# Four consecutive tokens per partition in the first pass of a state-space and attention block

## The chip, the cores and the metric

The kernel runs on one core of a Trainium2 chip. The metric is the device time of one execution in microseconds (us), lower is better. Beside it there is the profile of one execution.

## The reference

The input u holds 16 sequences of 512 tokens of 128 values. Cut to what matters:

```
xn  = layernorm(u)                                   # over the 128 values of a token
y   = C( scan( B( rmsnorm(xn) * norm_w ) ) ) + D     # 64 states; state[t] = a * state[t-1] + drive[t]
ffn = two layers of { x += attention(x) in windows of 64 ; x += hidden(layernorm(shift(x))) } on xn
out = u + y + ffn(xn)
```

The scan runs over the tokens of a sequence in order, so the order of the tokens along the scanned axis is part of what is computed; which partition a token passes through on the way is not.

## The kernel before

There are two parts, one after the other. The **first pass** goes over the 16 sequences in pairs (m = 0 to 7; g = 0, 1 is the sequence of the pair), here called turns. The **layer steps** then run the two layers over the sequences. Between the two parts all engines meet, after SyncE has waited until every store of the first pass has landed (line 286).

In the first pass a sequence lies in the tile u with tokens on the partitions: 128 partitions, TILES = 4 tokens each. One turn does this:

- SyncE loads u (line 234) well ahead of its use.
- VectorE takes the statistics of every token (L396, L407); GpSimd works out the inverse deviation and shift (L294 to L301) and the rms factor (L302 to L309).
- ScalarE normalises into xn, one instruction for each of the four token tiles (L479).
- TensorE turns the four tiles of a sequence by multiplying with the identity, into p_x (L545), and spreads the rms factors of all tokens over the 64 states, into p_rms (L564). Column P*t + p of both holds the token of partition p, tile t.
- ScalarE copies p_x into xnT (copy_turned, L492) and p_rms into rms_all (copy_rms, L486), 512 columns each: copy_turned(m, 0), copy_rms(m), copy_turned(m, 1) in this order.
- TensorE projects xnT onto the states (L554); VectorE multiplies by rms_all (drive, L416) and scans (L423).
- In the next turn but one of its loop TensorE multiplies the states by C, one matmul for each token tile and sequence, into p_y (outputs, L576). The states are the stationary operand, so a token becomes a partition again. VectorE adds p_y to u (L431), and SyncE stores the sums to the DRAM tensor first_sums (L251).
- SyncE copies xnT into the tile xT (L242, L243), from which the layer steps start.

The order on each engine is written out by hand, and semaphores tie the engines together. TensorE's order in a loop turn n is: outputs(n - 2), turn_normalised(n - 1, 0), spread_rms(n - 1), turn_normalised(n - 1, 1), project(n - 1, 0), project(n - 1, 1). VectorE's is: statistics and variances of n, add_sums(n - 2), scale_drive(n - 1), scan(n - 1).

ScalarE begins with nine loads of small constants on its own DMA queue (L513; the last is norm_w), waits for all of them, takes one exponential of them (L515) and a second (L517), and only then normalises. SyncE's DMAs are on the queue q1, ScalarE's on q10.

The layer steps read first_sums back into the tile acc (L785 and L777), by the view acc_tok, and write the output by the view out_tok.

Of the kernel before, what the change touches and what calls it, by code (L numbers as in the profile page):

```python
# [26 lines left out]
P = 128  # L27
# [3 lines left out]
TILES = SEQ // P  # L31
# [49 lines left out]
def wait(eng, sem, value):  # L81

    if not (isinstance(value, int) and value <= 0):
        eng.wait_ge(sem, value)


def build(nc, i, out, acc_dram):

    u_tok = i["u"].rearrange("b (t p) d -> b p t d", p=P)
    out_tok = out.rearrange("b (t p) d -> b p t d", p=P)  # L90
    acc_tok = acc_dram.rearrange("b (t p) d -> b p t d", p=P)

    with ExitStack() as ctx:
        def sb(name, shape, dt=F32):
            return ctx.enter_context(nc.sbuf_tensor(name, shape, dt))

        w = {
            "ident": sb("ident", [P, P]),
            "ident_b": sb("ident_b", [P, P], BF16),
            "q_mask": sb("q_mask", [P, 2, P], BF16),  # L100
            "minus_half": sb("minus_half", [P, TILES]),
            "epsilon": sb("epsilon", [P, TILES]),
            "zero": sb("zero", [P, TILES]),
            "newton_top": sb("newton_top", [P, 2 * HEADS]),
            "turns": sb("turns", [P, LAYERS, TILES, 2, 2, DH]),
            "wqkv_hi": sb("wqkv_hi", [P, LAYERS, 3 * INNER], F32R),
            "wqkv_lo": sb("wqkv_lo", [P, LAYERS, 3 * INNER], F32R),
            "w1_hi": sb("w1_hi", [P, LAYERS, 2 * HID], F32R),
            "w1_lo": sb("w1_lo", [P, LAYERS, 2 * HID], F32R),
            "wo_hi": sb("wo_hi", [P, LAYERS, PAIRS, D], F32R),  # L110
            "wo_lo": sb("wo_lo", [P, LAYERS, PAIRS, D], F32R),
            "w2_hi": sb("w2_hi", [HM, LAYERS, HB, D], F32R),
            "w2_lo": sb("w2_lo", [HM, LAYERS, HB, D], F32R),
            "b1": sb("b1", [HM, LAYERS, 2 * HB]),
            "b2": sb("b2", [P, LAYERS]),
            "xT": sb("xT", [P, NB * (SEQ + 1)]),
        }
        with ExitStack() as first:
            first_pass(nc, first, i, u_tok, acc_tok, w)
        with ExitStack() as layers:  # L120
            layer_steps(nc, layers, acc_tok, out_tok, w)

# [4 lines left out]
def first_pass(nc, ctx, i, u_tok, acc_tok, w):  # L127


    def sb(name, shape, dt=F32):  # L130
        return ctx.enter_context(nc.sbuf_tensor(name, shape, dt))

    def pb(name, shape, dt=F32):
        return ctx.enter_context(nc.psum_tensor(name, shape, dt))

    def sem(name):
        return ctx.enter_context(nc.semaphore(name))
# [18 lines left out]
    c_mat = sb("c_mat", [2 * S, D])  # L156
# [4 lines left out]
    u = sb("u", [P, NB * SEQ])  # L161
# [9 lines left out]
    xnT = sb("xnT", [P, 2, 2, SEQ])  # L171
    drive = sb("drive", [2 * S, SEQ])
    rms_all = sb("rms_all", [2 * S, SEQ])
    states = sb("states", [2 * S, SEQ])

    p_x = [pb(f"p_x{h}", [P, SEQ]) for h in range(2)]
    p_proj = [pb(f"p_proj{h}", [2 * S, SEQ]) for h in range(2)]
    p_rms = pb("p_rms", [2 * S, SEQ])
    p_y = [pb(f"p_y{h}", [P, SEQ]) for h in range(2)]
# [9 lines left out]
    xn_ready, xn_turned, xnT_ready, xT_in = sem("xn_ready"), sem("xn_turned"), sem("xnT_ready"), [sem(f"xT_in{h}") for h in range(2)]  # L189
    projected, drive_ready, rms_spread, rms_copied, scanned = sem("projected"), sem("drive_ready"), sem("rms_spread"), sem("rms_copied"), sem("scanned")  # L190
# [4 lines left out]
    for g in range(2):  # L195
        rows = slice(S * g, S * (g + 1))
# [26 lines left out]
    def there(m):  # L223
        return 0 <= m < PAIR_STEPS
# [247 lines left out]
    @block.scalar  # L472
    def _(act):
        def normalise(m, g):
            h = m % 2
            act.wait_ge(shift_ready, m + 1)
            wait(act, xn_turned, 2 * (m - 1) + g + 1)
            for t in range(TILES):
                last = nc.scalar.activation(xn[:, g, t], u[:, bass.ds((2 * m + g) * SEQ + t * D, D)], ACT.Identity,  # L479
                                            scale=rstd[:, h, g, t:t + 1], bias=shift[:, h, g, t:t + 1])  # L480
            last.then_inc(xn_ready, 1)

        def copy_rms(m):
            act.wait_ge(rms_spread, m + 1)
            wait(act, drive_ready, m)
            nc.scalar.copy(rms_all[:, :], p_rms[:, :]).then_inc(rms_copied, 1)  # L486

        def copy_turned(m, g):
            act.wait_ge(xn_turned, 2 * m + g + 1)
            wait(act, projected, 2 * (m - 2) + g + 1)  # L490
            wait(act, xT_in[m % 2], 2 * 16 * (m // 2))
            nc.scalar.copy(xnT[:, m % 2, g], p_x[g][:, :]).then_inc(xnT_ready, 1)  # L492

        def round_wo():
            act.wait_ge(out_in, 16 * len(outs))
            nc.scalar.copy(w["wo_hi"][:, :], wo_raw[:, :]).then_inc(wo_split, 1)

        def round_w2():
            act.wait_ge(w2_in, 16 * len(w2s))
            for rows, js in thirds:  # L500
                nc.scalar.copy(w["w2_hi"][rows, :, js], w2_raw[rows, :, js]).then_inc(w2_split, 1)

        def round_wqkv(l):
            act.wait_ge(wqkv_in, 16 * len(wqkvs))
            nc.scalar.copy(w["wqkv_hi"][:, l], wqkv_raw[:, l]).then_inc(wqkv_split, 1)

        def round_w1(l):
            act.wait_ge(w1_in, 16 * LAYERS)
            act.wait_ge(norm_in, 16 * len(norms))
            nc.scalar.activation(w["w1_hi"][:, l], w1_raw[:, l], ACT.Copy, scale=ln_g[:, l:l + 1]).then_inc(w1_split, 1)  # L510

        for dst, src in early:
            act.dma_start(dst, src).then_inc(early_in, 16)  # L513
        act.wait_ge(early_in, 16 * len(early))
        nc.scalar.activation(col[:, 0:1], dt_a[:, 0:1], ACT.Exp, scale=-1.0).then_inc(sigm, 1)  # L515
        act.wait_ge(col_done, 5)
        nc.scalar.activation(col[:, 7:8], col[:, 5:6], ACT.Exp).then_inc(expd, 1)  # L517
        for m in range(PAIR_STEPS):
            for g in range(2):
                normalise(m, g)  # L520
            copy_turned(m, 0)
            copy_rms(m)
            copy_turned(m, 1)
            if m == 2:
                round_wqkv(0)
            if m == 3:
                round_wo()
            if m == 4:
                round_w1(0)
                round_w1(1)  # L530
            if m == 5:
                round_wqkv(1)
            if m == 6:
                round_w2()
        act.preload_act_table_set(EXP_TABLES)

    @block.tensor
    def _(pe):
# [29 lines left out]
        def outputs(m):  # L568
            if not there(m):
                return  # L570
            pe.wait_ge(scanned, m + 1)
            wait(pe, acc_ready, 2 * m)
            for t in range(TILES):
                for g in range(2):
                    rows = slice(S * g, S * (g + 1))
                    last = nc.tensor.matmul(p_y[g][:, P * t:P * (t + 1)], states[rows, P * t:P * (t + 1)], c_mat[rows, :],  # L576
                                            start=True, stop=True)
                    if t == TILES - 1:
                        last.then_inc(y_done, 1)
# [18 lines left out]
        for n in range(PAIR_STEPS + 2):  # L598
            outputs(n - 2)
            turn_normalised(n - 1, 0)  # L600
            spread_rms(n - 1)
            turn_normalised(n - 1, 1)
            project(n - 1, 0)
            project(n - 1, 1)
            if n == 6:
                fold()
# [1043 lines left out]
```

## Time and profile before

| | |
|---|---|
| median of 3 runs | 1383.43 us |
| lowest and highest | 1377.06 and 1383.65 us |
| the profiled execution's own time | 1375.13 us |
| its span in the profile | 1373.1 us |
| mean granted TensorE clock | 0.983 |
| TensorE matmul, VectorE, ScalarE, GpSimd busy | 93%, 92%, 68%, 79% of the span |
| start of the layer steps | 87.00 us |
| bytes read from and written to HBM | 12.49 and 8.39 MB |

The span is what the profiler recorded from the first to the last instruction; the execution's time lies 2 us above it. The busy shares are averages over both parts. In the tables below, times in the first column of a timeline are us from the start of the span.

### The profile page before, as it was taken

Reading aid. Unit: us, or ns where it says so; the run is one execution under the profiler, and the core shown is the slowest. Engines: PE = TensorE matmul, PEld = TensorE weight load, DVE = VectorE, ACT = ScalarE, POOL = GpSimd, SP = SyncE. Lnnn points to the kernel's source line nnn. Section 1 sums busy time; section 2 is a strip of 40 time slices with the busy share of each in tenths; the row PEclk is TensorE's granted clock in tenths of the full one; section 3 lists DMA queues with packets and bytes.
Section 4 is the critical chain, followed back from the end, with each engine's and each line's share of the span. In section 5 each row is a group of like instructions: output and inputs, shape, how many; then the busy total and the mean of one; then the engine's idle time right before and its main releaser. Section 6 shows DMA issues by size and latency. Waiting matters only on the chain.

```text
span 1373.1 us, 41553 instructions
## 1 busy us (share of the span) xinstructions
PE 1283.3 (93%) x14362; PEld 1036.0 (75%) x14362; DVE 1264.9 (92%) x2438; ACT 928.1 (68%) x1859; POOL 1078.1 (79%) x1235
## 2 busy tenths in 40 slices
PE   4758999999999999999999999999999999999974
PEld 2436788887888888888888788888888888887863
DVE  6759999999999999999999999999999999999962
ACT  4644676667777667766777667666777666667752
POOL 6747788888888888888888888888888888888851
PEclk9879999999999999999999999999999999999997
DMA  7741011011110011101110111111111111111100
GB/s 223 189 100 32 21 29 25 20 25 27 27 27 19 19 27 27 23 19 27 27 29 21 25 40 43 23 35 42 42 42 34 34 42 33 27 40 42 42 17 23
DMA packets 159703, 55.15 MB, mean 40 GB/s; under 512 B 121976, under 2 KB 156834, under 8 KB 159650
## 3 DMA queue, kind: packets, MB, share of 16 engines
q1 hardware_dynamic: 158738, 54.29, 16.7%
q8 instruction: 32, 0.52, 0.2%
q10 hardware_dynamic: 912, 0.17, 0.1%
q14 instruction: 21, 0.17, 0.0%
HBM read 12.49 MB, written 8.39 MB: 15 GB/s over the span
## 4 chain that ended last, share of the span: by engine, by line
PE 74%; DVE 10%; issue 6%; ACT 2%; POOL 1%; DVEq 1%; POOLq 0%; ACTq 0%
PE p_s L1327 7%; PE p_s L1317 6%; PE p_o L1338 5%; PE p_t L1344 4%; PE p_t L1279 4%; PE p_k L1338 4%; DVE rot L1066 4%; PE p_k L1288 3%; PE p_s L1309 3%; PE p_key L1257 2%; PE p_q L1344 2%; PE p_q L1257 2%; PE p_v L1257 2%; PE p_v L1258 2%; PE p_v L1259 2%
## 5 line engine op out<-in xcount | busy, mean ns | idle before, releaser
L815 POOL TENSOR_TENSOR qk_n<-rot 128x1024 f32<-128x1024 f32 x128 | 306.0, 2391 | 9.1 <-DVE rot L1066 8.6
L824 POOL TENSOR_TENSOR qk_n<-qk_n,rn 128x1024 f32<-128x1024 f32 x128 | 244.1, 1907 | 10.0
L832 POOL TENSOR_TENSOR oT_lo<-oT,oT_hi 128x512 fp32r<-128x512 f32 x128 | 164.2, 1284 | 10.6 <-ACT oT_hi L942 10.5
L1097 DVE TENSOR_REDUCE mx<-p_s 128x4 f32<-128x512 f32 x256 | 171.9, 682 | 0.5
L1104 DVE TENSOR_TENSOR below<-p_s,mx 128x512 f32<-128x512 f32 x256 | 169.4, 682 | 1.1
L927 ACT ACTIVATE probs<-p_s 128x512 f32<-128x512 f32 x256 | 146.0, 596 | 30.4 <-PE p_s L1327 24.0
L1066 DVE TENSOR_TENSOR rot<-p_q,turns 128x1024 f32<-128x1024 f32 x128 | 154.8, 1210 | 5.3 <-ACT sq L903 4.5
L1066 DVE TENSOR_TENSOR rot<-p_key,turns 128x1024 f32<-128x1024 f32 x128 | 155.5, 1215 | 1.4 <-POOL qk_n L815 1.3
L1076 DVE TENSOR_REDUCE ss<-sq 128x16 f32<-128x1024 f32 x128 | 155.1, 1212 | 1.0
L1327 PE MATMUL p_s<-ident,below 128*128 128x128 f32 x1024 | 148.4, 272 | 5.0 <-DVE below L1104 4.1
L903 ACT ACTIVATE sq<-p_key 128x512 f32<-128x512 f32 x128 | 77.0, 602 | 99.6 <-PE p_key L1259 53.2
L935 ACT COPY oT<-p_t 128x512 f32<-128x512 f32 x128 | 74.4, 581 | 103.2 <-PE p_t L1344 103.2
L1327 PEld LDWEIGHTS p_s<-ident,below 128*128 128x128 f32 x1024 | 122.1, 140 | 23.5 <-DVE below L1104 5.2
L1317 PE MATMUL p_s<-kT,qT 64*64 64x128 f32 x4096 | 134.0, 269 | 0.0
L903 ACT ACTIVATE sq<-p_q 128x512 f32<-128x512 f32 x128 | 76.6, 599 | 80.9 <-PE p_q L1259 77.5
L1317 PEld LDWEIGHTS p_s<-kT,qT 64*64 64x64 f32 x4096 | 121.2, 133 | 8.8
L1338 PEld LDWEIGHTS p_o<-v_mix,probs 128*64 128x64 f32 x1024 | 69.2, 137 | 39.4 <-issue 39.1
L858 POOL TENSOR_TENSOR g_lo<-gated,g_hi 114x512 fp32r<-114x512 f32 x64 | 82.2, 1285 | 17.3 <-ACT g_hi L999 17.3
L1091 DVE COPY qT<-p_t 128x512 f32<-128x512 f32 x128 | 88.4, 691 | 5.5 <-PE p_t L1279 3.6
L1338 PE MATMUL p_o<-v_mix,probs 128*64 128x65 f32 x1024 | 86.0, 227 | 4.1 <-issue 1.5
L1344 PE MATMUL p_t<-ident,o_tok 128*128 128x128 f32 x512 | 79.4, 278 | 9.1 <-DVE o_tok L1114 5.2
L1338 PE MATMUL p_o<-v_own,probs 128*64 128x65 f32 x1024 | 87.0, 228 | 0.0
(188 smaller groups left out, 3807.7 us busy)
## 6 DMA issues: line engine op xcount, KB each, us to landing
v_mix<-v_own SPq DMA_DIRECT2D x224, 128.0 KB, 2.7
u<-in_u SPq DMA_DIRECT2D x16, 256.0 KB, 4.6
xT<-xnT SPq DMA_DIRECT2D x16, 256.0 KB, 4.2
first_sums<-u SPq DMA_DIRECT2D x16, 256.0 KB, 3.7
acc<-first_sums SPq DMA_DIRECT2D x16, 256.0 KB, 3.1
out<-acc SPq DMA_DIRECT2D x16, 256.0 KB, 2.7
wqkv_raw<-in_wqkv SPq DMA_DIRECT2D x2, 768.0 KB, 9.1
w_raw<-in_w SPq DMA_DIRECT2D x2, 341.0 KB, 5.7
```

Of the source, the lines that this page charges most:

```text
L815: nc.gpsimd.tensor_tensor(qk_n[:, r % 2].rearrange("p a (h d) -> p a h d", h=2), rot[:, 0].rearrange("p a (h d) -> p a h d", h=2), rot_swa ...
L824: nc.gpsimd.tensor_tensor(qk_n[:, r % 2], qk_n[:, r % 2], rn[:, r % 2].unsqueeze(2).to_broadcast([P, 2 * HEADS, DH]), ALU.mult).then_inc(q ...
L832: nc.gpsimd.tensor_tensor(oT_lo[:, :, at], oT[:, r % 2], oT_hi[:, :, at].bitcast(F32), ALU.subtract).then_inc(o_lo_ready, 1)
L903: nc.scalar.activation(sq[:, HEADS * part:HEADS * (part + 1), :].rearrange("p h d -> p (h d)"), (p_q, p_key)[part][:, :], ACT.Square).then ...
L1066: nc.vector.tensor_tensor(rot[:, :, HEADS * part:HEADS * (part + 1), :], heads.unsqueeze(1).to_broadcast([P, 2, HEADS, DH]), w["turns"][:, ...
L1076: nc.vector.tensor_reduce(ss[:, :, 0], sq[:, :, :], AX.X, ALU.add).then_inc(ss_sum, 1)
L1097: nc.vector.tensor_reduce(mx[:, g, :], p_s[g][:, :, :], AX.X, ALU.max).then_inc(max_done[g], 1)
L1104: nc.vector.tensor_tensor(below[g][:, :, :], p_s[g][:, :, :], mx[:, g, :].unsqueeze(2).to_broadcast([P, PAIRS, P]), ALU.subtract).then_inc ...
L1317: last = nc.tensor.matmul(p_s[g][own, j, :], qT[rows, j, own], kT[rows, j, at:at + P], start=False, stop=True, skip_group_check=True)
L1327: last = nc.tensor.transpose(p_s[g][:, j, :], below[g][:, j, :], w["ident"][:, :])
L1338: last = nc.tensor.matmul(p_oh[g][own, j, :], probs[g][:, j, own], v[:, r, 2 * j + g, :], start=True, stop=True, skip_group_check=True)
L1344: last = nc.tensor.transpose(dst[:, P * c:P * (c + 1)], src(c), w["ident"][:, :])
```

## The change

The load of u and the store of the sums use a view of DRAM in which partition p holds the tokens 4p to 4p + 3 instead of p, 128 + p, 256 + p and 384 + p. In DRAM these four are 2 KB in one piece; before, they were four pieces of 512 bytes. In the tile u the four tokens of a partition stay side by side as before.

Token tile t of xn then holds the tokens 4p + t, and so does tile t of p_x and p_rms. Where ScalarE copies these two to SBUF it writes column p of tile t to position 4p + t, a step of four floats (16 bytes), so that xnT, xT, rms_all, drive and states have their tokens in order. For the outputs TensorE reads every fourth column of the states, from t on, as the stationary operand, so that p_y matches u again.

The layer steps keep their views: they read first_sums and write the output with p, 128 + p, ... on a partition. The instructions of every engine and their order are the same as before; only the patterns named here differ.

```diff
@@ -86,7 +86,9 @@
-    u_tok = i["u"].rearrange("b (t p) d -> b p t d", p=P)
+    u_tok = i["u"].rearrange("b (p t) d -> b p t d", p=P)
+    sum_tok = acc_dram.rearrange("b (p t) d -> b p t d", p=P)
     out_tok = out.rearrange("b (t p) d -> b p t d", p=P)
     acc_tok = acc_dram.rearrange("b (t p) d -> b p t d", p=P)
@@ -116,7 +118,7 @@
-            first_pass(nc, first, i, u_tok, acc_tok, w)
+            first_pass(nc, first, i, u_tok, sum_tok, w)
@@ -483,13 +485,13 @@
         def copy_rms(m):
...
-            nc.scalar.copy(rms_all[:, :], p_rms[:, :]).then_inc(rms_copied, 1)
+            nc.scalar.copy(rms_all[:, :].rearrange("s (p t) -> s t p", t=TILES), p_rms[:, :].rearrange("s (t p) -> s t p", t=TILES)).then_inc(rms_copied, 1)
         def copy_turned(m, g):
...
-            nc.scalar.copy(xnT[:, m % 2, g], p_x[g][:, :]).then_inc(xnT_ready, 1)
+            nc.scalar.copy(xnT[:, m % 2, g].rearrange("d (p t) -> d t p", t=TILES), p_x[g][:, :].rearrange("d (t p) -> d t p", t=TILES)).then_inc(xnT_ready, 1)
@@ -573,7 +575,7 @@
-                    last = nc.tensor.matmul(p_y[g][:, P * t:P * (t + 1)], states[rows, P * t:P * (t + 1)], c_mat[rows, :],
+                    last = nc.tensor.matmul(p_y[g][:, P * t:P * (t + 1)], states[rows, :].rearrange("s (p t) -> s t p", t=TILES)[:, t], c_mat[rows, :],
                                             start=True, stop=True)
```

## Rows read from the trace of the kernel before

**Rows 1.** The page: span; granted clock in 40 slices; queue q10 (packets, MB, share).

```profile
span 1373.1 us, 41553 instructions
...
PEclk9879999999999999999999999999999999999997
...
q10 hardware_dynamic: 912, 0.17, 0.1%
```

**Rows 2.** Windows: length; PE, PEld, DVE, ACT, POOL busy; clock; DMA share; GB/s.

```profile
28.80:36.00 7.20, 5.11 (x44) 3.05 (x44) 5.30 (x21) 5.93 (x13) 4.64 (x8) 1.00 0.87 227
...
50.40:61.00 10.60, 8.45 (x52) 5.40 (x52) 5.29 (x22) 7.43 (x16) 9.41 (x16) 0.68 0.63 163
```

**Rows 3.** Timeline of one turn: start, length, what, idle time before it.

```profile
30.15 0.97 PEld L576 LDWEIGHTS p_y<-c_mat,states 64*128 64x128 f32 x16 [2.96 <-DVE states L423]
30.15 1.16 PE L576 MATMUL p_y<-c_mat,states 64*128 64x128 f32 x16 [2.08 <-DVE states L423]
...
31.25 0.66 PE L545 MATMUL p_x<-ident,xn 128*128 128x128 f32 x4
...
32.85 0.66 PE L545 MATMUL p_x<-ident,xn 128*128 128x128 f32 x4
32.97 0.59 ACT L486 COPY rms_all<-p_rms 128x512 f32<-128x512 f32 x1 [0.45 <-PE p_rms L564]
...
33.44 1.82 PE L554 MATMUL p_proj<-xnT,b_mat 128*64 128x512 f32 x4
33.55 0.59 ACT L492 COPY xnT<-p_x 128x512 f32<-128x512 f32 x1
...
35.30 0.69 DVE L416 TENSOR_TENSOR drive<-p_proj,rms_all 128x512 f32<-128x512 f32 x1 [1.81 <-PE p_proj L554]
...
36.03 1.26 DVE L423 TENSOR_TENSOR_SCAN states<-decay,drive 128x512 f32<-128x512 f32 x1
```

**Rows 4.** Timeline of the start of the kernel.

```profile
0.73 0.46 ACTq L513 DMA_DIRECT2D ident<-in_ident  x1
...
9.99 0.25 POOL L301 TENSOR_SCALAR u_shift<-small 128x8 f32<-128x8 f32 x1
...
11.54 0.20 ACT L515 ACTIVATE col<-dt_a 128x1 f32<-128x1 f32 x1 [4.09 <-DMA norm_w<-in_norm_w]
...
12.85 3.17 ACT L479 ACTIVATE xn<-u,u_shift,rstd 128x128 f32<-128x128 f32 x8
```

**Rows 5.** DMA queues from 3 to 4 us: packets, MB, share of 16 engines.

```profile
q1 hardware_dynamic: 610, 0.30, 114.7%
q10 hardware_dynamic: 68, 0.01, 4.8%
```

**Rows 6.** DMA queue q10 from 6 to 7 us.

```profile
q10 hardware_dynamic: 88, 0.01, 7.4%
```

**Rows 7.** DMA from 12 to 14 us: packets by size, and q1.

```profile
DMA packets 353, 0.81 MB, mean 403 GB/s; under 512 B 22, under 2 KB 240, under 8 KB 353
...
q1 hardware_dynamic: 353, 0.81, 103.4%
```

**Rows 8.** Groups by form in the first pass: busy us, mean ns, idle before.

```profile
L505 ACT CAST wqkv_hi<-wqkv_raw 128x1536 fp32r<-128x1536 f32 x2 | 3.0, 1476 | 0.0
```

**Rows 9.** Timeline of turns 5 and 6.

```profile
53.71 1.12 PE L545 MATMUL p_x<-ident,xn 128*128 128x128 f32 x4 [0.86 <-ACT xn L479]
...
57.82 0.59 ACT L492 COPY xnT<-p_x 128x512 f32<-128x512 f32 x1 [0.45 <-PE p_x L545]
...
60.24 0.69 DVE L416 TENSOR_TENSOR drive<-p_proj,rms_all 128x512 f32<-128x512 f32 x1 [5.22 <-PE p_proj L554]
...
70.42 0.59 ACT L492 COPY xnT<-p_x 128x512 f32<-128x512 f32 x1 [0.30 <-PE p_x L545]
```

**Rows 10.** The end of the first pass: SyncE's longest wait there, and what follows.

```profile
SPq L286 <- DMA first_sums<-u: 2.3, 1, 2.3
...
87.00 0.38 SPq L785 DMA_DIRECT2D acc<-first_sums  x1
```

## The prediction

> **What bounds the kernel now.** I read the page first. TensorE's row of granted clock is at full speed in nearly every slice behind the first pass [rows 1]. The layer steps take the 1286 us from 87.0 us to the span's end at 1373.1 [rows 1, 10], and the change leaves them alone: they start from xT in SBUF, whose layout stays, and read first_sums from DRAM in the old order. So I look only at the first pass, the 87.0 us ahead of that.
>
> Second view: the first pass cut into stretches from scan to scan. A usual turn (one pair of sequences) takes 7.2 us; TensorE is busy 5.1 of it, VectorE 5.3, ScalarE 5.9, the DMA engines 87% [rows 2]. No engine is full. So I went to a third view, the timeline of one turn, to see what closes the ring [rows 3]. It reads: behind a scan the outputs on TensorE (30.15, 1.16 us), then in TensorE's order the first turned tile (31.25), the spread of rms and the second turned tile (32.85). Meanwhile ScalarE copies p_rms (32.97 to 33.56) and, with no gap, the second turned tile (33.55 to 34.14). The projection of that tile follows, drive at 35.30, and the next scan at 36.03 (1.26 us); from scan to scan it is the 7.20 us of the window. The reader is to see two things. Of ScalarE's three copies per turn two lie on this ring, one behind the other: copy_rms, because copy_turned(m, 1) stands right behind it, and copy_turned(m, 1) itself. copy_turned(m, 0) lies beside the spread of rms. And no transfer is in the ring: in steady turns nothing waits for u_in or xT_in.
>
> Fourth view: the start. ScalarE idles 4.09 us until norm_w has landed at 11.54; the shift that the first normalisation needs was being written at 9.99 and done at 10.24 [rows 4]. So the first turn begins when ScalarE's nine small constants are there, not when u is. Last view: the end, where SyncE waits 2.3 us for the last store of sums before the layer steps can start [rows 10].
>
> **The change, part by part.** No instruction is added, removed or moved on any engine; what changes is the access pattern of 32 transfers, 24 ScalarE copies and the stationary side of the 64 output matmuls (128 passes).
>
> *Transfers of u.* In the kernel before, a load of u is 512 pieces of 512 B; in the changed one it is 128 of 2 KB. Between 3 and 4 us, when q1 carried little else, 610 packets took 114.7% of 16 engines: 16 us x 1.147 / 610 = 30 ns each [rows 5]. For long pieces the nearest rows are those of wqkv: 353 packets, 240 of them short, took 16 x 2 us x 1.034 = 33.1 us; less 240 x 30 ns that leaves 25.9 us for 113 packets of some 6.1 KB, or 38 ns per KB, so about 75 ns for 2 KB [rows 7]. One load then costs the engines 128 x 75 / 16 = 0.6 us instead of 512 x 30 / 16 = 0.96 us. In the steady turns this buys nothing, because nothing waits there. At the start the first four loads, which SyncE issues beside the constants, take 2.4 us of the engines instead of 3.8, 1.4 less. How much of it reaches norm_w is not in the trace: q10 is served at 68 packets per us beside the short pieces of u [rows 5], and at 88 between 6 and 7 us, when the longer pieces of rot_raw moved too [rows 6]. Bounds: a gain of at most 2.6 us (xn could start at 10.24 instead of 12.85 [rows 4]); a loss of at most 2.6 us (all 912 packets of q10 [rows 1] at the slowest rate, 68 per us, take 13.4 us, from the first issue at 0.73 to 14.1 instead of 11.5). I take -0.5 us, a third of the 1.4, since q10 went on at much the same pace whatever q1 carried.
>
> *The last store.* It lands 2.3 us after SyncE begins to wait [rows 10]. By the same prices its pieces need 0.3 us less. I take -0.2; bounds 0 and -0.4.
>
> *ScalarE's copies with a step of 16 bytes.* No instruction of the trace writes with such a step. From below the copy stays at 0.59 us. From above, each element takes twice its time: a copy of 1536 elements costs 1476 ns [rows 8] and one of 512 costs 590 [rows 3], so 0.87 ns each, 512 of them 0.44 us, and the copy becomes 1.03 us. A row that is near in form, the same copy without the step, is at the lower bound; the elements, the source and the partitions stay. I take 0.
>
> *TensorE's stationary operand with a step of 16 bytes.* Nor is there a row for this. A group has sixteen weight loads, busy for 0.97 us, 61 ns each, and sixteen passes in 1.16 us, 73 ns each [rows 3]; loads lie under passes. From below nothing changes. From above a load takes twice its time, 122 ns, and sets the pace in place of the 73: +49 ns each, 0.8 us per group. The nearest row is again the present one. I take 0.
>
> One rule of the Trainium skill speaks against both choices. Advanced Engine Details and Errata, section SBUF Cachelines, says that SBUF works in lines of 16 bytes, that at least two hits on a line are needed for full performance, and that another line at every access is penalised; four floats are one line, so here each access meets a new one. By it both copies and loads would be at their upper bounds and the sum +9.9 us instead of -0.7. No row of this trace shows it; I keep it as a rival.
>
> *What would hide a longer copy, turn by turn.* In turns 1, 2, 3 and 7 nothing: both copies are back to back on the ring. In turn 5, with TensorE at its lower clock, the second copy starts after 0.45 us of idling, which covers a longer copy_rms; turn 6 has 0.30 [rows 9]. Turn 0, the first, I count like turn 5. Turn 4's tail is covered: TensorE then waits 0.86 us for xn of turn 5 [rows 9].
>
> *Sum.* -0.5 - 0.2 = -0.7 us against the profiled execution's own 1375.13 us: 1374.4. The median of the runs shown is 1383.43, 0.6% above that execution, with runs from 1377.06; the forecast for a median is 1383.4 - 0.7 = 1382.7 us. Half a per cent, 6.9 us, is about what a measurement of this kernel can tell from no change.
>
> **The rivals.**
> *ScalarE pays for its step.* +0.44 us per copy. Turns 1, 2, 3, 7: 4 x 0.88 = 3.5; turns 0 and 5: 0.44 each; turn 4: 0; turn 6: 0.44 + 0.14. Together +5.0, less 0.7: +4.3 us, 1387.7. For it: the two copies stand on the ring without a gap [rows 3]. Against it: the same copy without the step is the nearest row. Alone it stays under the 6.9 us.
> *TensorE pays for its step.* +0.8 us in seven of eight groups (turn 4's lies under the 0.86 us wait): +5.6, less 0.7: +4.9, 1388.3. For it: scan to outputs to the next turn is a bare chain. Against it: load and pass alternate between row halves 0 to 63 and 64 to 127, so some of it overlaps.
> *Both pay: a turn of the ring grows by 0.88 + 0.8 us.* +5.0 + 5.6 - 0.7 = +9.9, 1393.3. This is the case on the slower side; it decides from about 1.0 us more per turn, at which seven turns make 6.9 us.
> *The constants are held up.* If ScalarE's queue gets its turn only after each 2 KB piece of SyncE's, the loss is up to 2.6 us: +2.6 - 0.2 = +2.4, 1385.8. For it: norm_w is the thing waited for. Against it: q10's rate rose, not fell, when 2 KB pieces ran [rows 5, 6]. DMA: Bandwidth & Descriptors, section Queues, rings and completion order, of the Trainium skill says an engine drains a whole packet of one ring before it turns to another, which would bear out this rival.
> *The clock falls elsewhere.* In turn 5 the stretch from the first turned tile (53.71) to drive (60.24) took 6.5 us at the lower clock [rows 9]; in the turn of [rows 3] it is 35.30 - 31.25 = 4.0. So a turn at the lower level, 1.2 GHz, costs 2.5 us: three more of them +7.5, less 0.7 (1390.2). Or turns 5 and 6, of which the first had a granted clock of 0.68 on average [rows 2], run at 2.4 GHz: -5 - 0.7 (1377.7), and the scatter of the runs can carry that past 0.5%. Ahead of the fall TensorE was busy 5.1 of 7.2 us [rows 2], as in the turns before. The start and the length of the turns move, so neither can be excluded.
>
> **How the numbers follow.** My forecast 0.45; ScalarE alone 0.12; TensorE alone 0.15; both 0.12; constants held up 0.05; clock lower 0.05; clock higher 0.06. The time is the first case's. Its own range is 1376 to 1386, for the scatter of the runs. For 8 in 10 the range reaches down to 1375.5 and up to 1394, past both paying. Slower by over 0.5% takes all of "both", most of the lower clock and a third of the two single ones with scatter: 0.12 + 0.04 + 0.11 = 0.27. Faster takes most of the higher clock and a little scatter: 0.07. The rest, 0.66, is within 0.5%.
>
> **What the profile after would show.** Packets of q1 fewer by 32 x 384 = 12,288. The copies (two lines further down, at 488 and 494) at 586 ns median: then the ring keeps 7.2 us from scan to scan; 1.0 us instead, with the ring at 8.1, would bear out the first rival. The group of 16 output passes at 1.16 us, or near 2. norm_w landing at about 11 us; the first pass over at about 86.3 instead of 87.0. I am wrong if the scans lie more than 7.4 us apart in turns 1 to 4, or if the layer steps' 1286 us move by more than 2.

## The result: 1.1% slower, and the profile after

The median went from 1380.24 us (4 runs, 1376.18 to 1383.65) to 1395.3 us (4 runs, 1391.03 to 1397.4): a ratio of 1.0106, 95% interval 1.0063 to 1.015. The profiled execution took 1394.75 us, close to its median; that of the kernel before, 1375.13 us, lies 5.1 us under its own, so the two profiles differ by more (19.6 us) than the medians do (15.1).

The page of the changed kernel, the lines that answer to [rows 1], and the queue q1, whose line before the change stands last:

```profile
span 1392.6 us, 41553 instructions
...
PEclk9878999999999999999999999999999999999997
...
q1 hardware_dynamic: 146450, 54.29, 16.0%
q10 hardware_dynamic: 912, 0.17, 0.1%
...
q1 hardware_dynamic: 158738, 54.29, 16.7%
```

The span grew by 19.5 us. Where, one row of the timeline says, the first load of the layer steps, which stood at 87.00 [rows 10]:

```profile
104.34 0.40 SPq L787 DMA_DIRECT2D acc<-first_sums  x1
```

So 17.3 us of the 19.5 are in the first pass. The layer steps take 1288.3 us instead of 1286.1. ScalarE's rounding of the last sequence's input says where that was lost, before and after:

```profile
1268.97 0.61 ACT L896 CAST h_hi<-xT 128x512 fp32r x1
...
1286.93 0.61 ACT L898 CAST h_hi<-xT 128x512 fp32r x1
```

Counted from the first load of the layer steps it stands 0.6 us later than before. So 1.5 of the 2.2 us were lost in the last 104 us, where TensorE has waits and its granted clock falls and rises at other times than before; whether that is the whole reason is not shown.

The windows from scan to scan, with the columns of [rows 2]; turn m is the window that ends with the scan of pair m, so the seven windows are turns 1 to 7. These are turns 2, 5 and 6:

```profile
32.23:42.38 10.15, 7.62 (x44) 4.96 (x44) 5.38 (x22) 6.01 (x9) 4.64 (x8) 0.83 0.76 226
...
63.43:73.34 9.91, 8.14 (x52) 5.53 (x52) 5.37 (x21) 7.52 (x13) 6.03 (x10) 0.83 0.48 130
73.34:86.48 13.14, 9.87 (x65) 6.97 (x64) 9.70 (x24) 7.43 (x16) 7.45 (x9) 0.74 0.30 80
```

A usual turn takes 10.15 us instead of 7.20, and its granted clock is 0.83 instead of 1.00. Over the seven turns the periods add up to 75.5 us instead of 58.8. Turn 5, which stood still for xn before and lost the clock, is the only one that did not grow (9.91 against 10.56). Behind the last scan come another 0.6 us (7.54 against 6.96).

The timeline of that usual turn, which answers to [rows 3]:

```profile
33.51 1.95 PEld L578 LDWEIGHTS p_y<-c_mat,states 64*128 64x128 f32 x16 [2.92 <-DVE states L425]
33.51 2.24 PE L578 MATMUL p_y<-c_mat,states 64*128 64x128 f32 x16 [2.04 <-DVE states L425]
...
35.68 1.11 PE L547 MATMUL p_x<-ident,xn 128*128 128x128 f32 x4
...
36.72 1.74 PE L566 MATMUL p_rms<-ident,rms 128*64 128x128 f32 x16
...
38.39 0.66 PE L547 MATMUL p_x<-ident,xn 128*128 128x128 f32 x4
38.51 1.08 ACT L488 COPY rms_all<-p_rms 128x512 f32<-128x512 f32 x1 [0.61 <-PE p_rms L566]
...
39.37 1.12 ACT L494 COPY xnT<-p_x 128x512 f32<-128x512 f32 x1
...
40.54 1.07 PE L556 MATMUL p_proj<-xnT,b_mat 128*64 128x512 f32 x2 [0.49 <-ACT xnT L494]
41.65 0.69 DVE L418 TENSOR_TENSOR drive<-p_proj,rms_all 128x512 f32<-128x512 f32 x1 [4.54 <-PE p_proj L556]
...
42.38 1.22 DVE L425 TENSOR_TENSOR_SCAN states<-decay,drive 128x512 f32<-128x512 f32 x1
```

Read as differences between starts, against [rows 3]:

| link of the ring | before | after | more |
|---|---|---|---|
| outputs to first turned tile | 30.15 to 31.25, 1.10 | 33.51 to 35.68, 2.17 | 1.07 |
| first turned tile to second, over the spread of rms | 31.25 to 32.85, 1.60 | 35.68 to 38.39, 2.71 | 1.11 |
| second turned tile to its copy, over copy_rms | 32.85 to 33.55, 0.70 | 38.39 to 39.37, 0.98 | 0.28 |
| copy to drive | 33.55 to 35.30, 1.75 | 39.37 to 41.65, 2.28 | 0.53 |

The four add up to 2.99 of the turn's 2.95 us; from the scan to the outputs it is 0.04 less.

The first link is the stepped weight loads, the last two are the stepped copies (0.81 together). The second link is made of instructions that the change does not touch. What they lost, the granted clock in five stretches of the same turn says:

```profile
33.50:34.50 1.00, 0.99 (x8) 0.99 (x10) 1.00 (x6) 0.00 (x0) 0.00 (x0) 1.00 1.01 256
34.50:35.67 1.17, 1.17 (x10) 0.95 (x10) 1.12 (x12) 0.00 (x0) 0.00 (x0) 0.57 1.00 352
35.67:36.70 1.03, 1.03 (x6) 0.71 (x4) 0.88 (x2) 0.00 (x0) 0.80 (x2) 0.50 0.78 223
36.70:38.30 1.60, 1.60 (x17) 1.50 (x16) 0.41 (x1) 1.07 (x1) 1.44 (x3) 0.57 0.96 314
38.30:39.00 0.70, 0.70 (x9) 0.45 (x5) 0.00 (x0) 0.49 (x1) 0.53 (x4) 1.00 1.00 338
```

The clock falls from 2.4 to 1.2 GHz in the middle of the outputs, stays there through the first turned tile (1.11 us instead of 0.66) and most of the spread of rms, and comes back before the second one. Ahead of the fall TensorE had idled 2.04 us for the scan, as before the change [rows 3], and some 0.5 us for the copy of xnT, which is new: the row at 40.54 has it in the next turn of the loop, 0.49 us.

The groups by form (busy us, mean ns, idle before):

```profile
L578 PE MATMUL p_y<-c_mat,states 64*128 64x128 f32 x128 | 17.9, 440 | 18.4 <-DVE states L425 18.4
L494 ACT COPY xnT<-p_x 128x512 f32<-128x512 f32 x16 | 17.6, 1099 | 23.5 <-PE p_x L547 23.5
...
L578 PEld LDWEIGHTS p_y<-c_mat,states 64*128 64x128 f32 x128 | 15.6, 324 | 24.7 <-DVE states L425 24.7
```

A copy takes 1099 ns instead of some 590. The weight loads are about as slow at full clock (eight passes in the first us of the group) as behind it. A whole stepped group at a granted clock of 0.51, then one at 1.00 (from the run with stepped loads alone and transposes, below), then a group without a step at the lower clock, from turn 6 of the kernel before:

```profile
55.09 2.24 PE L578 MATMUL p_y<-c_mat,states 64*128 64x128 f32 x16 [3.28 <-DVE states L425]
55.10:57.20 2.10, 2.10 (x16) 1.94 (x16) 2.10 (x4) 0.00 (x0) 0.00 (x0) 0.51 0.60 204
...
38.72 2.14 PE L579 MATMUL p_y<-c_mat,states 64*128 64x128 f32 x16 [1.02 <-DVE states L426]
...
64.46 2.08 PE L576 MATMUL p_y<-c_mat,states 64*128 64x128 f32 x16 [1.47 <-DVE states L423]
```

At full clock the step sets the pace (2.14 against 1.16 us); at the lower clock a group takes 2.1 to 2.2 us with the step or without.

A fourth thing lengthened single turns. The scan, 1.22 us as a rule, took 2.47 us ahead of turn 4:

```profile
51.62 2.35 POOL L324 TENSOR_TENSOR wo_lo<-wo_raw,wo_hi 128x1024 fp32r<-128x1024 f32 x1 [0.45 <-ACT wo_hi L498]
...
52.57 2.47 DVE L425 TENSOR_TENSOR_SCAN states<-decay,drive 128x512 f32<-128x512 f32 x1
```

It ended 1.07 us behind GpSimd's subtraction, which ran beside it. The scan of pair 5 did the same before (3.43 us, to 1.08 us behind wqkv_lo) and after (3.98 us, 1.08 us behind it). As the turns move, these meetings change: over all scans they cost 2.1 us more than before, out of the 16.7.

### The profile page after: what moved, and what is told of

The parts are those of the page before. It is cut to its first block, busy times and chain, and to the rows that moved or that the text cites. A ratio compares the mean times of both kernels' runs of the same rounds, so it can differ in the third digit from the quotient of the medians.

```text
span 1392.6 us, 41553 instructions
## 1 busy us (share of the span) xinstructions
PE 1298.7 (93%) x14362; PEld 1047.1 (75%) x14362; DVE 1266.3 (91%) x2438; ACT 937.6 (67%) x1859; POOL 1077.5 (77%) x1235
## 4 chain that ended last, share of the span: by engine, by line
PE 74%; DVE 10%; issue 6%; ACT 2%; POOL 1%; DVEq 1%; POOLq 0%; ACTq 0%
PE p_s L1329 7%; PE p_s L1319 6%; PE p_o L1340 4%; PE p_t L1346 4%; PE p_t L1281 4%; PE p_k L1340 4%; DVE rot L1068 3%; PE p_k L1290 3%; PE p_s L1311 2%; PE p_key L1259 2%; PE p_q L1346 2%; PE p_q L1259 2%; PE p_v L1259 2%; PE p_key L1261 2%; PE p_key L1260 2%
```

## The experiments

"The transposes" below are 128x128 transposes of the identity into PSUM that nobody reads, put where TensorE waits. Where the runs of a kernel are given, the ratio is to the kernel before on the same chip.

### Each part alone

```diff
# copies only, on the kernel before; the same with t=TILES for xnT <- p_x
-nc.scalar.copy(rms_all[:, :], p_rms[:, :])
+nc.scalar.copy(rms_all[:, :].rearrange("s (p t) -> s t p", t=TILES), p_rms[:, :].rearrange("s (t p) -> s t p", t=TILES))
```

> The kernel before, with nothing changed but that ScalarE's 24 copies write with a step of four floats; the tokens of xnT and rms_all are then in another order than the rest expects, so this computes something else. Theory A (three causes: stepped copies, stepped weight loads, and a TensorE clock that falls in every turn once the loads are stepped): copies 1.08 to 1.12 us, a steady turn 8.0 us instead of 7.2, granted clock 1.00 in turns 1 to 4, the first pass about 92 us instead of 87, the run +4 to +6 us. Theory B (the clock falls as soon as a turn is longer than some 7.2 us, whatever makes it longer): the clock falls here too, a steady turn 9 us or more, the first pass 98 us or more, the run +10 us or more.

Measured: 1387.5 us, ratio 1.0061 (1.0037 to 1.0086). Two windows from scan to scan and the copy:

```profile
33.57:42.89 9.32, 7.00 (x44) 4.29 (x44) 5.26 (x22) 6.04 (x9) 4.63 (x8) 0.82 0.92 245
42.89:50.87 7.98, 5.44 (x44) 3.05 (x44) 5.26 (x22) 7.38 (x14) 3.83 (x8) 1.00 0.78 200
...
L492 ACT COPY xnT<-p_x 128x512 f32<-128x512 f32 x16 | 17.5, 1093 | 13.8 <-PE p_x L545 13.8
```

The run was 9.0 us longer and the first pass over at 98.3 us, nearer to B than to A. But both theories were half right. The copies cost what A says, 7.98 - 7.20 = 0.8 us per turn, where the clock stays; and the clock falls in some of the turns though no weight load is stepped, as B says (but not in every longer turn). Turns 1 to 4 were 9.53, 9.32, 7.98 and 9.46 us.

```diff
# states only, on the kernel before
-states[rows, P * t:P * (t + 1)], c_mat[rows, :]
+states[rows, :].rearrange("s (p t) -> s t p", t=TILES)[:, t], c_mat[rows, :]
```

> The kernel before, with nothing changed but that the outputs read the states with a step of four columns as stationary operand; the tokens of p_y are then in another order than u, so this computes something else. Theory A: the group of 16 loads and passes takes 2.24 us instead of 1.16, the granted clock falls behind it in every turn, a steady turn is 7.2 + 1.1 + 1.1 = 9.4 us, the first pass about 99 us, the run +11 to +14 us. Theory B (the clock needs the longer copies too): a steady turn 8.3 us at full clock, the first pass about 94 us, the run +6 to +8 us.

Measured: 1392.02 us, ratio 1.0095 (1.006 to 1.0129).

```profile
32.44:42.01 9.57, 7.53 (x44) 5.04 (x44) 5.38 (x22) 4.83 (x10) 4.63 (x8) 0.82 0.91 240
```

The first pass was over at 101.3 us, the run 13.6 us longer. Theory A: the clock falls in each of the seven turns (0.81 to 0.85), with copies of 584 ns. The stepped loads alone bring most of the loss, and the clock's fall comes with them. The two parts do not add up (0.61% and 0.95% against 1.06% together), since in each run the clock's fall is paid as well (1.3 us in turn 2 of copies only, 9.32 against 7.98).

```diff
# pieces only, on the kernel before
-    u_tok = i["u"].rearrange("b (t p) d -> b p t d", p=P)
+    u_tok = i["u"].rearrange("b (p t) d -> b p t d", p=P)
+    sum_tok = acc_dram.rearrange("b (p t) d -> b p t d", p=P)     # and first_pass gets sum_tok
```

> The kernel before, with nothing changed but the 2 KB pieces of loads and stores; the scan then meets the tokens in another order, so this computes something else. Both theories: norm_w lands 0.3 us earlier at most, turns stay at 7.2 us, the first pass is over between 86 and 87 us, no difference within 0.5% in the run. A rival, that the pieces themselves cost time: a first pass longer than 88 us.

Measured: 1378.88 us over 10 runs, ratio 1.0001 (0.9983 to 1.002).

```profile
30.37:37.55 7.18, 5.11 (x44) 3.05 (x44) 5.29 (x21) 5.92 (x12) 4.63 (x9) 1.00 0.98 303
...
81.58:88.05 6.47, 1.16 (x16) 0.97 (x16) 2.65 (x5) 0.00 (x0) 0.00 (x0) 0.79 0.72 225
```

The pieces buy nothing that the run shows. The last window, with the last store in it, is 0.5 us shorter than the 6.96 of before. The first pass ended at 88.05, just past the 88 that was to speak for the rival, pieces that cost time. The turns speak against it, 7.17 to 7.19 us in turns 1 to 4. The pass began later: norm_w was there 0.9 us later, at 12.48, and then two of VectorE's small operations took 1.0 us longer, beside work of GpSimd, so that the first scan came 2.0 us later. The landing of norm_w scatters whatever the pieces are: 11.48 to 12.58 us in six profiles with 512 bytes, 10.77 to 13.02 in six with 2 KB.

### The clock

```diff
# behind the projections of each turn, in the changed kernel
+            for k in range(8):
+                nc.tensor.transpose(p_fold_bank[:, P:2 * P], w["ident"][:, :], w["ident"][:, :])
```

> The changed kernel, with eight more 128x128 transposes of the identity into an unused part of p_fold's bank behind each turn's projections, where TensorE waits two us for the scan; they add work that nobody reads. Theory A (the clock is a third cause, worth 1.1 us per turn): the granted clock stays at 1.00 through the steady turns, turned tiles 0.66 and the spread of rms 1.1 us again, the group of stepped loads stays at 2.2 us, a turn is 9.0 us instead of 10.1, the run 7 to 9 us faster than the changed kernel. Theory B (the stepped loads themselves slow what stands behind them, and the clock is a mark of that): a turn stays at 10.1 us and the granted clock at 0.83.

Measured: 1393.88 us, ratio 1.0121 (1.0084 to 1.0158) to the kernel before, so no measurable gain on the changed one.

```profile
32.41:41.35 8.94, 7.44 (x55) 4.88 (x53) 5.38 (x22) 5.98 (x9) 4.63 (x8) 1.00 0.86 256
...
50.29:61.88 11.59, 8.06 (x55) 5.24 (x53) 8.95 (x23) 7.01 (x13) 5.91 (x9) 0.85 0.56 164
```

In three turns (8.94, 8.94 and 8.93 us) the clock stayed at 1.00, and they were 1.2 us shorter than the changed kernel's 10.15: the mechanism of A. In the other four it fell all the same (0.75 to 0.85), so the expected 7 to 9 us did not come. The number of transposes was a guess, and in four turns it did not do.

To price each part at full clock, the kernel before and three others got more of them:

```diff
+        keep_busy(1, 6)                      # ahead of the first turn; k transposes into p_fold's bank
+            keep_busy(n, 8)                  # behind the projections of each turn
+        for k in range(18):                  # behind the last outputs
+            nc.tensor.transpose(p_rms[:, 0:P], w["ident"][:, :], w["ident"][:, :])
+        for k in range(12):                  # in the layer steps, ahead of the first projection
+            nc.tensor.transpose(p_q[:, 0:P], w["ident"][:, :], w["ident"][:, :])
```

> The kernel before (pieces of 512 bytes, no step anywhere) with transposes of the identity that nobody reads, in TensorE's idle places of the first pass: six ahead of the first turn, eight behind each turn's projections, eighteen behind the last outputs, twelve ahead of the first projection of the layer steps. If the clock's fall is paid for in the first pass whatever the change does, the granted clock stays at 1.00 in turns 5 and 6 and at the start of the layer steps; turns 5 and 6 take 8 to 9.5 us each instead of 10.6 and 11.9, and the run is 4 to 8 us faster than the kernel before. Rival: GpSimd's long subtractions hold those two turns, not the clock; then they keep their length within 1 us and the run its time.

Measured: 1375.63 us over 12 runs, ratio 0.9972 (0.9957 to 0.9986). Turns 5 and 6, which took 10.56 and 11.93 us:

```profile
52.38:60.77 8.39, 6.27 (x55) 3.90 (x53) 5.26 (x21) 6.70 (x14) 7.20 (x15) 1.00 0.63 158
60.77:71.12 10.35, 10.35 (x81) 7.88 (x79) 10.11 (x24) 5.14 (x12) 6.32 (x4) 0.84 0.66 167
```

Turn 5 gained 2.2 us at full clock. Turn 6 gained 1.6 but missed the 8 to 9.5 that was expected, and its clock fell; the scan ahead of it took 1.22 us instead of 3.43, without GpSimd beside it, so its gain is not shown to be the clock's. Turn 7, 7.14 before, grew to 8.47. The seven turns took 56.29 us instead of 58.81, but the first scan came 2.1 us later, and the first pass ended at 86.84 us, as good as before. The run won 0.28%, 3.7 us between the medians, just short of the 4 to 8 expected. What changed over the executions is the mean granted clock: 0.987 to 0.990, where the kernel before has 0.978 to 0.985 and its executions of 0.978 take 1381 to 1384 us, those of 0.984 or more 1373.6 to 1376.5.

```diff
# copies only, on the kernel before with the transposes
+nc.scalar.copy(rms_all[:, :].rearrange("s (p t) -> s t p", t=TILES), ...)     # and xnT alike
```

> The kernel before with ScalarE's 24 copies writing with a step of four floats, and with the transposes that hold TensorE busy; its tokens are in another order than the rest expects, so it computes something else. The copies' share alone, at full clock: a steady turn 8.0 us in every one of turns 1 to 3, not the 9.3 to 9.5 that two of three took without the transposes.

One run, 1383.17 us, and the window:

```profile
39.54:47.52 7.98, 6.46 (x55) 3.90 (x53) 5.27 (x22) 7.37 (x14) 4.63 (x9) 1.00 0.85 216
```

Turns 2 and 3 took 7.98 us and turn 1 8.46 (behind a first scan of 1.71 us), all three at full clock. Turn 4 took 9.02 us, at full clock too: a subtraction on VectorE (wqkv_lo) took 3.84 us instead of 1.73 beside one of GpSimd's.

```diff
# the change with the step on the reading side of ScalarE's copies, and with the transposes
+nc.scalar.copy(xnT[:, m % 2, g].rearrange("d (p t) -> d p t", t=TILES), p_x[g][:, :].rearrange("d (t p) -> d p t", t=TILES))
```

> The change with ScalarE's copies reading PSUM with a step and writing SBUF without one, and with the transposes that hold TensorE busy, as in the kernel before with them. It computes the reference. Left of the change's three costs is the stepped weight load alone. If the three add up as told: the granted clock 1.00 in turns 1 to 3, a steady turn 7.2 + 1.0 = 8.2 us, the first pass 7 to 8 us longer than the 86.8 of the kernel before with the transposes, the run 1382 to 1385 us. If the loads slow what stands behind them in some way of their own, a steady turn stays above 9 us.

Measured: 1386.32 us over 10 runs, ratio 1.0048 (1.0033 to 1.0063); the profiled execution was its fastest, 1378.28 us.

```profile
37.44:45.56 8.12, 7.10 (x55) 4.87 (x53) 5.38 (x22) 6.20 (x14) 4.62 (x9) 1.00 0.69 201
```

Turns 2 and 3 took 8.13 and 8.12 us at full clock; turn 4 lost it (9.68 us at 0.82). The seven turns took 6.7 us more together than in the kernel before with the transposes (62.95 against 56.29); the first pass ended only 3.9 us later, at 90.8 us, where 7 to 8 were expected, since its first scan came 2.9 us earlier. The median was 1 us above the expected range. The profiled execution had a mean granted clock of 0.988, the eight that took over 1385 us had 0.983 to 0.985. As an estimate, 0.005 less of the mean over 1384 us is some 14 us more at the lower of two levels, 1 and 0.5, which can cost up to 7 us; the median lies 8 us above the profiled execution. Where in the kernel it falls no trace shows.

The steady turns then close:

| | turn, us | granted clock |
|---|---|---|
| kernel before | 7.20 | 1.00 |
| stepped copies alone, with transposes | 7.98, + 0.78 | 1.00 |
| stepped loads alone, with transposes | 8.12, + 0.92 | 1.00 |
| both, with transposes (turns 2, 3 and 5) | 8.94; 7.20 + 0.78 + 0.92 = 8.90 | 1.00 |
| both, without the transposes (changed kernel) | 10.15, + 1.21 | 0.83 |

### The size and the side of the step

```diff
# on the kernel before: steps of two floats
+nc.scalar.copy(rms_all[:, :].rearrange("s (h p t) -> s h t p", h=2, t=2), p_rms[:, :].rearrange("s (h t p) -> s h t p", h=2, t=2))
+states[rows, :].rearrange("s (h p t) -> s h t p", h=2, t=2)[:, t // 2, t % 2], c_mat[rows, :]
```

> The kernel before with both steps at two floats (8 bytes) instead of four: copies write every second float of a half, outputs read every second column of a half; the tokens are then in another order than the rest expects, so this computes something else. If what counts is how many accesses fall into one line of 16 bytes, with two enough: copies 0.59 us, the group of 16 loads and passes 1.16 us, a turn 7.2 us, the run as the kernel before. If any step costs: copies about 1.1 us and the group 2.2 us, a turn of 10 us, the run 15 us longer.

Measured: 1379.0 us over 10 runs, ratio 1.0002 (0.9984 to 1.002).

```profile
L492 ACT COPY xnT<-p_x 128x512 f32<-128x512 f32 x16 | 9.9, 620 | 14.4 <-PE p_x L545 14.4
...
31.93 1.21 PE L576 MATMUL p_y<-c_mat,states 64*128 64x128 f32 x16 [2.04 <-DVE states L423]
```

Step two costs 0.03 us per copy and 0.05 us per group; step four costs 0.5 and 1.1. Turn 2 took 7.24 us at full clock. In its profiled execution, one of its slowest (1383.75 us), turns 1 and 3 lost the clock (9.02 and 8.70 us at 0.81 and 0.80), and turn 4 took 9.03 us at full clock, with 3.85 us for VectorE's subtraction beside GpSimd's; the runs as a whole do not differ from the kernel before. So a turn can lose the clock with almost no longer links than before.

```diff
# the change with the step in TensorE's writes to PSUM, and plain copies
+nc.tensor.transpose(p_x[g][:, :].rearrange("d (p t) -> d t p", t=TILES)[:, t], xn[:, g, t], w["ident"][:, :])
```

> The change with the step in another place: TensorE writes the turned tiles and the spread rms factors into PSUM with a step of four floats, ScalarE copies without a step; states stay stepped as stationary operand, pieces 2 KB. It computes the reference. If the step costs where ScalarE writes to SBUF and not where TensorE writes to PSUM: copies 0.59 us, transposes 0.66 us per four at full clock as before, a steady turn 9.6 us as with the states alone, the run 3 to 5 us faster than the changed kernel. If PSUM pays as well: four transposes 1.0 us or more, the spread 1.8 us or more at full clock, and a turn of 10.5 us or more.

Measured: 1390.58 us, ratio 1.0087 (1.0058 to 1.0116). The copies and a turned tile at full clock:

```profile
L494 ACT COPY xnT<-p_x 128x512 f32<-128x512 f32 x16 | 9.4, 585 | 22.8 <-PE p_x L547 22.8
...
30.11 0.66 PE L547 MATMUL p_x<-ident,xn 128*128 128x128 f32 x4
```

Four transposes that write PSUM with a step of four floats take 0.66 us, as before the change. The turn is 9.60 us, that of the states alone, and the run is 4.7 us faster than the changed kernel by the medians, but only 2.6 by the ratios, whose intervals overlap; so the 3 to 5 us expected are not decided.

```diff
# the change with the step on the reading side of both copies
+nc.scalar.copy(rms_all[:, :].rearrange("s (p t) -> s p t", t=TILES), p_rms[:, :].rearrange("s (t p) -> s p t", t=TILES))
```

> The change with ScalarE's copies written the other way round: they read PSUM with a step of 128 floats and write SBUF one float behind the other. It computes the reference. If only a stepped write to SBUF costs, copies take 0.59 us and a steady turn 9.6 us; if a stepped read from PSUM costs as much, copies take 1.0 us or more and a turn 10.1 us as in the changed kernel.

One run, 1388.87 us:

```profile
L494 ACT COPY xnT<-p_x 128x512 f32<-128x512 f32 x16 | 9.4, 585 | 21.9 <-PE p_x L547 21.7
...
32.22:40.33 8.11, 6.08 (x44) 4.02 (x44) 5.37 (x21) 4.82 (x10) 3.96 (x8) 1.00 0.91 274
```

ScalarE reads PSUM with a step of 128 floats at no cost; only its write to SBUF paid. The turn is 8.11 us where the clock stays (turn 7 is alike, 8.13) and 9.55 where it falls; the 9.6 that was expected held only where it fell.

### A version that beats both

```diff
# on the kernel before, with the transposes
+    u_tok = i["u"].rearrange("b (h p t) d -> b p h (t d)", h=2, p=P)        # pieces of 1 KB; sum_tok alike
+nc.scalar.copy(xnT[:, m % 2, g].rearrange("d (h p t) -> d h p t", h=2, t=2), p_x[g][:, :].rearrange("d (h t p) -> d h p t", h=2, t=2))
+states[rows, :].rearrange("s (h p t) -> s h t p", h=2, t=2)[:, t // 2, t % 2], c_mat[rows, :]
```

> A version meant to beat both: a partition holds two pairs of tokens that follow each other (pieces of 1 KB), ScalarE's copies read PSUM with a step and write none, the outputs read every second column of half the states, and the transposes hold TensorE busy. It computes the reference. If a step of two floats is free for the loads and a step on the PSUM side for the copies: groups of 1.2 us, copies of 0.59, turns of 7.2 to 7.3 us, the run as the kernel before with the transposes, 1374 to 1377 us, and faster than the kernel before by 0.2 to 0.3%. If the pieces matter once the rest is free, another 1 us less.

Measured: 1376.72 us over 11 runs, ratio 0.9981 (0.9971 to 0.9991).

```profile
37.87:45.07 7.20, 6.18 (x55) 3.95 (x53) 5.26 (x21) 6.21 (x14) 4.63 (x9) 1.00 0.86 250
```

It is 0.19% faster than the kernel before and so faster than the changed one. The regrouping of tokens, done with steps that cost next to nothing, shows no difference of its own: this kernel and the kernel before with the transposes (0.9972) have overlapping intervals. The gain of both goes with the mean granted clock, 0.988 or 0.989 here in every execution. The pieces, once more, bring nothing that shows.

## Why the prediction was wrong

**What bounds the first pass: right.** The ring from scan to scan, with two of ScalarE's three copies on it, is where the loss is, 16.7 of 17.3 us. The layer steps moved by 2.2 us, just over the 2 that was set as a bound. Where a wait was to cover the growth, around turns 4 and 5, it did in part: the two grew by 3.0 us together, about as much as one usual turn.

**The transfers: right in size, and off the path.** q1 has the 12,288 packets fewer. The last store took 0.5 us less where 0.2 was forecast. The gain of 0.5 us at the start cannot be seen in the scatter of norm_w, 11.5 to 12.6 us with small pieces and 10.8 to 13.0 with large ones. Nor were the constants held up: beside the 2 KB pieces, from 3 to 4 us, q10 moved more packets than the 68 of [rows 5].

```profile
q10 hardware_dynamic: 100, 0.02, 9.9%
```

The rule of the Trainium skill cited there (DMA: Bandwidth & Descriptors, section Queues, rings and completion order), a whole packet of one ring before the next, did not show as a delay in these rows.

**ScalarE's copies: the step that failed first, "I take 0".** The upper bound, 1.03 us, was the right end, and even short: 1.10. It cost 0.8 us per usual turn, as worked out for the first rival. The argument for 0, that the nearest row is the same copy without the step, was no argument: a row that lacks the property in question says nothing of its price.

**TensorE's loads: the second step, "I take 0" again.** The group took 2.14 us at full clock and 2.24 in the changed kernel; the upper bound made it 1.96. On the ring that is 0.92 to 1.07 us against the 0.8 of the rival. At full clock both steps together made the turn 1.74 us longer, where the rival "both pay" had 1.68.

The rule of the Trainium skill that I set against both (Advanced Engine Details and Errata, section SBUF Cachelines) held in its direction and in its threshold; the sizes came from rows. At two floats, two accesses per line of 16 bytes, the copy took 0.62 us and the group 1.21 us; at four floats, one per line, 1.10 and 2.24. I gave "both pay" a chance of 0.12 and should have made it the forecast. The section behind it on that page of the Trainium skill, PSUM Cachelines, says that any pattern in PSUM that is not contiguous slows matmuls much. Here the measurement differs: 0.66 us for four transposes that write with a step, as without.

**The clock: seen, but put in the wrong place.** A turn wholly at the lower clock was worked out to cost 2.5 us, and "the clock falls elsewhere" was made a rival of its own, as if it came without the stepped operands. In fact it came with them: it fell in every usual turn for a part of it, 1.2 us each. Copies alone lost the clock in some turns; loads alone in all turns of two profiles (states only, step into PSUM), but not in turns 2 and 7 of a third (step on the reading side). The term that was missing in the sum is this common one. The transposes showed its price, by taking it away in three turns.

**The sum.** Its base, a median of three runs at 1383.4, was 3.2 us above the median of four, 1380.2. From there "both pay", +9.9, gives 1390.1; the measured 1395.3 is 5.2 us more. The clock in the usual turns and the longer scans, which the sum had at nothing, are what the profiles show for that, and they carried the median past the top of the range, 1394.

**What stays open.** Why the clock falls in one turn and stays in the next, with nearly the same work in both (7.98 and 9.32 us with the copies alone, 8.94 and 10.25 with the transposes in the changed kernel), the traces do not tell. Nor do they show where the executions with stepped loads alone and the transposes, which range over 10 us (1378.28 to 1388.45), lose the clock. The kernel before, too, ranges from 1373.6 to 1383.6 us with its granted clock, and its one profile is of an execution of 1375.1 us; so how much of the 1.2 us per turn it pays itself in its slower ones is open. That VectorE's work waits for GpSimd's subtraction is read from where its rows end, and no run took the subtractions away.

## What to carry to other kernels

A step of 16 bytes on the SBUF side made ScalarE's copies and TensorE's groups of weight loads in fp32 1.8 to 1.9 times as long; put the step on the PSUM side, where it cost nothing here, or keep it at 8 bytes, where it cost 0.05 us or less. Before making DMA pieces larger, look whether anything waits for a transfer: here the two waits were at the start, and larger pieces alone changed nothing. Where a ring leaves TensorE idle in each turn, price a longer link with the clock at both levels, since the links that are not touched may slow down too. And look at what else moves with the turns: here GpSimd's long subtractions met VectorE's scans in other turns than before.

## What the runs showed of the hardware

- ScalarE, 128x512 floats from PSUM to SBUF: 586 ns; writing with a step of two floats 620 to 625 ns, of four 1079 to 1107 ns; reading PSUM with a step of 128 floats 585 ns.
- TensorE, sixteen loads of 64x128 floats and their passes: 1.16 us at full clock, 2.08 us at the lower; stationary columns two floats apart 1.21 us at full clock, four apart 2.14 us at full clock and 2.24 at the lower. One load: 188 ns (median), four apart 326 ns.
- TensorE writing PSUM with a step of four floats: 0.66 us for four transposes, as without.
- A scan on VectorE that takes 1.22 us took 2.47, 3.43 and 3.98 us beside a long GpSimd subtraction and ended 1.07 to 1.08 us behind it; a subtraction of 1.73 us took 3.84 and 3.85.
- Transposes that nobody reads, put in TensorE's waits, made the kernel before 0.28% faster, at a mean granted clock of 0.987 to 0.990 instead of 0.978 to 0.985.
